# Layer 1's turned one-hot: the node number read out of PSUM by an operation of two tensors

## The chip, the core and the metric

The kernel runs on one core of one Trainium2 chip. The metric is the device time of one launch in microseconds (us). Of several launches the median is given. The engines are TensorE (PE, with its weight loads as PEld), VectorE (DVE), ScalarE (ACT), GpSimd (POOL) and SyncE (SP, which here only starts transfers). SBUF is the on-chip memory of 128 partitions, and PSUM is the memory into which TensorE writes its products.

## What is computed

Two graph layers run on 6250 nodes of 128 features and 200000 edges, which are sorted by their target node `dst`. Layer 0 is attention over the edges. Layer 1, the one that the change touches, is this:

```python
e_in = jnp.concatenate([x[src], x[dst]], axis=-1)
edge_new = relu(e_in @ We1 + be1) @ We2 + be2
agg = jax.ops.segment_sum(edge_new, dst, num_segments=N)
mesh_new = relu(concatenate([x, agg]) @ Wn1 + bn1) @ Wn2 + bn2
x = layernorm(x + x + mesh_new)
```

## The kernel before

The edges are cut into 196 chunks of 1024 (`NCH` chunks of `CH = P * J`, with P = 128 and J = 8). Since `dst` is sorted, the targets of a chunk lie in a window of `W` = 80 nodes. Buffers go round in 7 slots (`SLOTS`), and each loop body holds 7 chunks. Between the layers two tables are written to memory: `p_table` holds x @ We1's first half per node, and `r_table` the second half plus the bias. With them, layer 1 does the following for each chunk, in `layer1_round`:

- SP (L1531 to L1535, L1516) loads `dst_c` (the targets, one edge per partition and column), `dst_row` (the same 1024 targets as int32, repeated on 80 partitions, 4 KB in each), `r_win` (80 rows of `r_table`) and, three chunks ahead, `src_i`. The loads of a slot wait for `sum_full` of the chunk that used the slot before.
- POOL (L1574) starts 8 indirect gathers of 128 rows each from `p_table` into `msg[u]`. They wait for the same `sum_full`, so POOL can be up to six chunks ahead.
- DVE makes two one-hot matrices in `hots`. `hot` (L1677, 128 partitions x 8 x 80) says for each edge which node of the window it goes to, and takes its row of numbers 0 to 79 out of PSUM (`p_iota`). `hotT` (L1681, 80 partitions x 8 x 128) is the same matrix turned: partition w compares the 1024 targets, less the window's start, with its own number w, which stands in `node_c`, an SBUF column. The order of reading is turned too (`w (p j) -> w j p`): one element out of every 8, that is 32 bytes apart. Only in the last chunk it is `w (j p) -> w j p`, element after element. There is one `hotT` buffer, so it waits for `edge_full[1]`, the end of the last products that read it.
- PE (L1591, `edges`) multiplies `hotT` with `r_win` into `p_edge`, which gives each edge its target's row. It waits for `hotT_done`, and for the adds of the chunk before on `both_done`.
- DVE (L1691, `boths`) adds `p_edge` to the gathered `msg` in two halves, ACT (L1640) takes the ReLU, and PE (L1603, L1605, `sums`) multiplies `msg` with `hot` into `p_sum`, and counts edges into `p_count`. DVE (L1701 to L1705, `add`) adds both into `acc`.

In the step of chunk c, DVE does `hots(c+1)`, `boths(c)`, `add(c-1)`, and PE does `sums(c-1)`, `edges(c+1)`. This order is written out by hand. From the 15th of the 28 turns on, PE, ACT and DVE also do a block of the node MLP and the last layernorm in every turn (`hidden`, `mesh`, `moments`, `normal`). The same window holds for every chunk, so the round runs once.

Of the kernel before, what the change touches and what calls it, by code (L numbers as in the profile page):

```python
# [6 lines left out]
F32 = mybir.dt.float32  # L7
BF16 = mybir.dt.bfloat16
I32 = mybir.dt.int32
ALU = mybir.AluOpType  # L10
ACT = mybir.ActivationFunctionType
AX_X = mybir.AxisListType.X

P = 128
D = 128
FE = 32
J = 8
CH = P * J
HALF = CH // 2
W = 80  # L20
# [14 lines left out]
def gnn_kernel(nc, x, src, dst, edge_attr, edge_weight, node_vec, time_w, time_b, Wx, bx, Wq, bq, Wk, bk,  # L35
# [28 lines left out]
    with ExitStack() as whole:  # L64
        def sb(name, shape, dt=F32, ctx=whole):
            return ctx.enter_context(nc.sbuf_tensor(name, shape, dt))

        def sem(name, ctx=whole):
            return ctx.enter_context(nc.semaphore(name))

        def val(eng, v):
            return v if isinstance(v, int) else eng.snap(v)

        def again(eng, s, v):

            if not isinstance(v, int) or v > 0:
                eng.wait_ge(s, v)
# [4 lines left out]
        iota_row = sb("iota_row", [P, W])  # L82

        start_i = sb("start_i", [1, NCH], I32)
        start_b = sb("start_b", [P, NCH])
# [354 lines left out]
        def pick_block(e, group):  # L440

            return e.value_load(block_i[0:1, bass.ds(group, 1)], min_val=0, max_val=LAST_BLOCK - 1)

        def pick(e, index):

            return e.value_load(start_i[0:1, bass.ds(index, 1)], min_val=0, max_val=N)  # L446

        def shift(c, k):

            return c[0] + (c[1] + k) // SLOTS, (c[1] + k) % SLOTS  # L450

        def number(c):
            return c[0] * SLOTS + c[1]

        def is_last(c):
            return isinstance(c[0], int) and number(c) == NCH - 1

        def is_first(c):
            return isinstance(c[0], int) and number(c) == 0
# [5 lines left out]
        def gathered(c):  # L465

            return gathered_before(c) + (16 * J - (16 * SKIP if is_last(c) else 0))
# [21 lines left out]
        with ExitStack() as ctx:  # L489
# [37 lines left out]
            level, p_iota, p_tb = p_turn[3][:, 0:W], p_turn[3][:, W:2 * W], p_turn[3][:, 2 * W:2 * W + FE]  # L527
# [48 lines left out]
            fixed = sem("fixed0")  # L576
# [786 lines left out]
        with ExitStack() as ctx:  # L1363
# [5 lines left out]
            hot = [sb(f"hot{k}", [P, J, W], ctx=ctx) for k in range(SLOTS)]  # L1369

            dst_row = [sb(f"dst_row{k}", [W, CH], I32, ctx=ctx) for k in range(SLOTS)]
            node_c = sb("node_c", [W, 1], ctx=ctx)
            node_sq = sb("node_sq", [W, W], ctx=ctx)
            in_win = sb("in_win1", [P, J], ctx=ctx)
            counts = sb("counts1", [1, W], ctx=ctx)
# [8 lines left out]
            hotT = sb("hotT", [W, J, P], ctx=ctx)  # L1384
# [2 lines left out]

            p_count = ctx.enter_context(nc.psum_tensor("p_count", [1, J // 2 * W], F32))

            p_iota = ctx.enter_context(nc.psum_tensor("p_iota", [P, W], F32))  # L1390
            p_hid = ctx.enter_context(nc.psum_tensor("p_hid", [P, 512], F32))
            p_mesh = ctx.enter_context(nc.psum_tensor("p_mesh", [P, 512], F32))

# [4 lines left out]
            hot_done = sem("hot_done")  # L1398
            hotT_done = sem("hotT_done")
# [9 lines left out]
            fixed = sem("fixed1")  # L1409
# [70 lines left out]
            def normal(e, n):  # L1480
                n1 = val(e, n + 1)
                e.wait_ge(root_done, n1)
                e.reciprocal(rstd[:, :], std[:, :]).then_inc(rstd_done, 1)
                e.wait_ge(rstd_done, n1)
                e.wait_ge(out_done, val(e, n * 16 + 1))
                for k in range(GB):
                    op = e.tensor_scalar(o_rows[:, k, :], y[:, k, :], mv[:, k, 0:1], rstd[:, k:k + 1], ALU.subtract, ALU.mult)
                op.then_inc(o_done, 1)
# [6 lines left out]
            def layer1_round(r):  # L1495
# [3 lines left out]
                with ExitStack() as c2:  # L1499
                    block = c2.enter_context(nc.Block())  # L1500

                    def count(c):

                        return (c[0] + base) * SLOTS + c[1]
# [155 lines left out]
                    @block.vector  # L1660
                    def _(e):
                        def hots(c):

                            i, u = c
                            n = count(c)
                            n0, n1 = val(e, n), val(e, n + 1)
                            e.wait_ge(loaded[u], val(e, (i + base) * 48 + 48))
                            again(e, hot_done, n0)
                            if is_last(c):

                                e.memset(dst_c[u][:, 0:DUP // P], -1).then_inc(cut_done, 1)
                                e.memset(dst_c[u][0:DUP % P, DUP // P:DUP // P + 1], -1).then_inc(cut_done, 1)
                                e.memset(dst_row[u][:, 0:DUP], -1).then_inc(cut_done, 1)
                                e.wait_ge(cut_done, val(e, r * 3 + 3))
                            e.tensor_scalar(in_win[:, :], dst_c[u][:, :], start_b[:, bass.ds(number(c), 1)], None, ALU.subtract).then_inc(in_win_done, 1)  # L1675
                            e.wait_ge(in_win_done, n1)
                            e.tensor_tensor(hot[u][:, :, :], in_win[:, :].unsqueeze(2).broadcast_to([P, J, W]),  # L1677
                                            p_iota[:, :].unsqueeze(1).broadcast_to([P, J, W]), ALU.is_equal).then_inc(hot_done, 1)
                            again(e, edge_full[1], n0)
                            row_j = "w (j p) -> w j p" if is_last(c) else "w (p j) -> w j p"  # L1680
                            e.tensor_scalar(hotT[:, :, :], dst_row[u][:, :].rearrange(row_j, j=J), start_b[0:W, bass.ds(number(c), 1)], node_c[:, 0:1],  # L1681
                                            ALU.subtract, ALU.is_equal).then_inc(hotT_done, 1)

                        def boths(c):
                            i, u = c
                            n1 = val(e, count(c) + 1)
                            e.wait_ge(rows_in[u], val(e, gathered(c)))
                            for h in range(2):
                                e.wait_ge(edge_full[h], n1)
                                part = msg[u][:, 4 * h:4 * h + 4, :]  # L1690
                                e.tensor_tensor(part, part, p_edge[h][:, :, :], ALU.add).then_inc(both_done[h], 1)  # L1691

                        def add(c):
                            n = count(c)
                            n0, n1 = val(e, n), val(e, n + 1)
                            start = pick(e, number(c))
                            again(e, added, n0)
                            again(e, added2, n0)
                            e.wait_ge(sum_full, n1)
                            here = acc[:, 0, bass.ds(start, W)]  # L1700
                            e.tensor_tensor(here, here, p_sum[:, :], ALU.add).then_inc(added, 1)  # L1701
                            e.tensor_reduce(counts[:, :], p_count[:, :].rearrange("o (j w) -> o w j", w=W), AX_X, ALU.add).then_inc(counted, 1)  # L1702
                            e.wait_ge(counted, n1)
                            here = acc[0:1, 1, bass.ds(start, W)]
                            e.tensor_tensor(here, here, counts[:, :], ALU.add).then_inc(added2, 1)  # L1705

                        def step(c):
                            if not is_last(c):
                                hots(shift(c, 1))
                            boths(c)  # L1710
                            if not is_first(c):
                                add(shift(c, -1))

                        if at_first:
                            e.tensor_copy(p_iota[:, :], iota_row[:, :]).then_inc(fixed, 1)
                            e.tensor_tensor(node_sq[:, :], ident[0:W, 0:W], iota_row[0:W, :], ALU.mult).then_inc(fixed, 1)
                            e.wait_ge(fixed, 2)
                            e.tensor_reduce(node_c[:, :], node_sq[:, :], AX_X, ALU.add).then_inc(fixed, 1)
                            e.wait_ge(fixed, 3)
                        def step_grouped(c, k):  # L1720
                            step(c)
                            if c[1] == 5:
                                moments(e, k, pick_block(e, k))
                            elif c[1] == 6:
                                normal(e, k)

                        hots((0, 0))
                        if at_first:
                            e.sem_inc(y_done, 1)
                            e.sem_inc(o_done, 1)  # L1730
                            chunks(e, step, grouped=step_grouped)
                        else:
                            chunks(e, step)
                        add((TURNS - 1, SLOTS - 1))
                        if at_first:
                            moments(e, GROUPS, LAST_BLOCK)
                            normal(e, GROUPS)
# [70 lines left out]
```

## Time and profile before

| | us |
|---|---|
| median of 3 launches (range) | 5468.96 (5464.19 to 5470.43) |
| the profiled launch, its time | 5470.57 |
| its span, first to last instruction | 5468.9 |
| layer 1's gathers, first and last start | 3101.9 and 5413.4 |
| DVE busy / POOL busy in the whole span | 2418.7 (44%) / 3115.7 (57%) |
| PE busy, and the mean granted clock as a share of 2.4 GHz | 3752.5 (69%), 0.726 |

Each row of a trace view gives a start or a count, a duration, the engine, the line and the operation with its output and inputs. In square brackets, or behind the bar, stands how long the engine was idle before it and what is inferred to have ended that wait. Two names need care. Semaphore numbers are used again in layer 1 after layer 0 has given them back, so a wait that is really for `sum_full` shows as "DMA top_d<-qk_table". And "remote" means that no visible event was found at the moment at which the wait ended.

### The profile page before, as it was taken

Reading aid. Unit: us, or ns where it says so; the run is one execution under the profiler, and the core shown is the slowest. Engines: PE = TensorE matmul, PEld = TensorE weight load, DVE = VectorE, ACT = ScalarE, POOL = GpSimd, SP = SyncE. Lnnn points to the kernel's source line nnn. Section 1 sums busy time; section 2 is a strip of 40 time slices with the busy share of each in tenths; the row PEclk is TensorE's granted clock in tenths of the full one; section 3 lists DMA queues with packets and bytes.
Section 4 is the critical chain, followed back from the end, with each engine's and each line's share of the span. In section 5 each row is a group of like instructions: output and inputs, shape, how many; then the busy total and the mean of one; then the engine's idle time right before and its main releaser. Section 6 shows DMA issues by size and latency. Waiting matters only on the chain. (4 is left out here: it accounts for less than half of the span.)

```text
span 5468.9 us, 78480 instructions
## 1 busy us (share of the span) xinstructions
PE 3752.5 (69%) x21933; PEld 3211.3 (59%) x21934; DVE 2418.7 (44%) x5831; ACT 1503.1 (27%) x2324; POOL 3115.7 (57%) x3202
## 2 busy tenths in 40 slices
PE   5777677777777777777676656666666766766667
PEld 2666676666666666666675435445445554555455
DVE  2554455444544545554454523333333343433334
ACT  2444444444444444444443400000000010100001
POOL 5355555555555555555552566666666666666664
PEclk7777777777777787777777856666666667667667
DMA  4222222222222222222222322222222322322232
GB/s 123 59 52 52 51 52 51 51 53 52 52 52 50 53 52 52 53 50 53 52 52 60 103 69 78 75 76 75 77 76 76 78 78 77 81 79 79 78 81 53
DMA packets 418713, 357.79 MB, mean 65 GB/s; under 512 B 269651, under 2 KB 346347, under 8 KB 418572
## 3 DMA queue, kind: packets, MB, share of 16 engines
q0 software_dynamic: 100032, 205.87, 15.5%
q1 hardware_dynamic: 310220, 146.51, 10.7%
q10 hardware_dynamic: 8386, 4.57, 0.3%
q8 instruction: 28, 0.46, 0.0%
q14 instruction: 47, 0.39, 0.0%
HBM read 335.56 MB, written 21.04 MB: 65 GB/s over the span
## 5 line engine op out<-in xcount | busy, mean ns | idle before, releaser
L701 POOL DMA_INDIRECT he<-h_table,src_i x1563 | 1481.8, 948 | 1389.7 <-PE p_sum L767 918.6
L1574 POOL DMA_INDIRECT msg<-p_table,src x1563 | 1570.9, 1005 | 749.3 <-issue 455.0
L1591 PE MATMUL p_edge<-r_win,hotT 80*128 80x128 f32 x3136 | 593.1, 355 | 552.4 <-DVE msg L1691 277.7
L1591 PEld LDWEIGHTS p_edge<-r_win,hotT 80*128 80x128 f32 x3136 | 531.0, 259 | 720.1 <-issue 466.0
L1640 ACT ACTIVATE msg<-msg 128x1024 f32<-128x1024 f32 x196 | 207.0, 1056 | 1891.1 <-DVE msg L1691 1560.3
L1603 PE MATMUL p_sum<-hot,msg 128*128 128x80 f32 x3136 | 560.0, 354 | 238.2 <-DVE acc L1705 176.9
L1603 PEld LDWEIGHTS p_sum<-hot,msg 128*128 128x128 f32 x3136 | 540.4, 267 | 275.7 <-issue 224.0
L932 DVE SCALAR_TENSOR_TENSOR score<-other,p_score 128x320 f32<-128x320 bf16 x392 | 188.8, 487 | 1093.4 <-remote 1053.0
L828 ACT ACTIVATE heT<-p_turn 128x512 f32<-128x512 f32 x588 | 311.6, 597 | 1036.0 <-remote 975.9
L742 PEld LDWEIGHTS p_score<-qk_win,heT 128*128 128x128 f32 x3136 | 557.1, 239 | 0.0
L742 PE MATMUL p_score<-qk_win,heT 128*128 128x80 f32 x3136 | 543.7, 306 | 0.0
L1681 DVE TENSOR_SCALAR hotT<-dst_row,start_b,node_c 80x1024 f32<-80x1024 int32 x196 | 237.6, 1212 | 668.8 <-remote 610.6
L740 PE MATMUL p_score<-qk_two,heT 128*128 128x160 f32 x1568 | 474.3, 393 | 0.7 <-ACT heT L828 0.3
L765 PE MATMUL p_sum<-qk,he 128*128 128x80 f32 x1792 | 252.9, 272 | 239.6 <-issue 238.1
L767 PE MATMUL p_sum<-qk,rest 128*65 128x80 f32 x1792 | 269.0, 321 | 188.0 <-issue 187.9
L767 PEld LDWEIGHTS p_sum<-qk,rest 128*65 128x65 f32 x1792 | 233.1, 209 | 253.5 <-issue 253.3
L1701 DVE TENSOR_TENSOR acc<-acc,p_sum 128x80 f32 x196 | 46.6, 238 | 728.7 <-DMA top_d<-qk_table 462.7
L1605 PE MATMUL p_count<-hot,ones 128*1 128x320 f32 x784 | 353.2, 586 | 13.3 <-issue 13.1
L765 PEld LDWEIGHTS p_sum<-qk,he 128*128 128x128 f32 x1792 | 228.4, 194 | 213.6 <-issue 211.7
L740 PEld LDWEIGHTS p_score<-qk_two,heT 128*128 128x128 f32 x1568 | 327.1, 258 | 17.9 <-issue 3.2
L765 PE MATMUL p_sum<-prob,he 128*128 128x80 f32 x1344 | 194.7, 274 | 198.4 <-issue 196.9
L837 ACT ACT_TABLE_LOAD x193 | 247.6, 1283 | 225.2 <-issue 185.2
(192 smaller groups left out, 4997.8 us busy)
## 6 DMA issues: line engine op xcount, KB each, us to landing
dst_row<-in_dst_dram SPq DMA_DIRECT2D x196, 320.0 KB
feat<-in_edge_attr_dram SPq DMA_DIRECT2D x196, 128.0 KB
he<-h_table,src_i POOLq DMA_INDIRECT x1563
msg<-p_table,src POOLq DMA_INDIRECT x1563
qk_win<-qk_table SPq DMA_DIRECT2D x196, 40.0 KB
qk_two<-qk_table SPq DMA_DIRECT2D x392, 20.0 KB
r_win<-r_table SPq DMA_DIRECT2D x196, 40.0 KB
qk_table<-qk SPq DMA_DIRECT2D x13, 512.0 KB
```

The lines of the kernel that those rows point to most:

```text
L701: e.indirect_dma_start(out=he[u][:, j, 0:ROW], out_offset=None, in_=h_table[:, :], in_offset=bass.IndirectOffsetOnAxis(ap=src_i[u][:, j:j ...
L740: e.matmul(p_score[h][:, k:k + 2, :], heT2[:, pair * P:(pair + 1) * P], qk_two[u][:, :, :], start=True, stop=False)
L742: mm = e.matmul(p_score[h][:, j % 4, :], heT1[:, j * P:(j + 1) * P], qk_win[u][:, :], start=False, stop=(j % 2 == 1))
L765: e.matmul(p_sum[:, 0, :], he[u][:, j, 1:ROW], prob[:, j, :], start=(j == 0), stop=(j == J - 1))
L767: mm = e.matmul(p_sum[0:A2, 1, :], rest[u][:, j // 2, :, j % 2], prob[:, j, :], start=(j == 0), stop=(j == J - 1))
L828: e.activation(to, p_turn[q][:, :], ACT.Copy).then_inc(turn_done[q], 1)
L837: e.activation(prob[:, :, :], prob[:, :, :], ACT.Exp).then_inc(prob_done, 1)
L1574: e.indirect_dma_start(out=msg[u][:, j, :], out_offset=None, in_=p_table[:, :], in_offset=bass.IndirectOffsetOnAxis(ap=src_i[u][:, j:j + 1 ...
L1591: mm = e.matmul(p_edge[h][:, j % 4, :], hotT[:, j, :], r_win[u][:, :], start=True, stop=True)
L1603: e.matmul(p_sum[:, :], msg[u][:, j, :], hot[u][:, j, :], start=(j == 0), stop=(j == J - 1))
L1605: mm = e.matmul(p_count[:, :], ones[:, 0:1], hot[u][:, 4 * h:4 * h + 4, :].rearrange("p j w -> p (j w)"), start=(h == 0), stop=(h == 1))
L1681: e.tensor_scalar(hotT[:, :, :], dst_row[u][:, :].rearrange(row_j, j=J), start_b[0:W, bass.ds(number(c), 1)], node_c[:, 0:1], ALU.subtract ...
```

## The change

`node_c` in SBUF is gone. The PSUM tile of `p_iota` gets one more column, `p_node`, and the node numbers are written there once, before the first chunk. The `hotT` compare turns from a `tensor_scalar` with two scalar pointers (window start, node number) into a `scalar_tensor_tensor`: first tensor `dst_row` (SBUF), scalar the window's start, second tensor `p_node` (PSUM) repeated along the 1024 elements. It computes the same numbers. No instruction is added, removed or moved on any engine; 196 compares change their form, and one reduction its target.

```diff
-            node_c = sb("node_c", [W, 1], ctx=ctx)
...
-            p_iota = ctx.enter_context(nc.psum_tensor("p_iota", [P, W], F32))
+            p_nodes = ctx.enter_context(nc.psum_tensor("p_iota", [P, W + 1], F32))
+            p_iota, p_node = p_nodes[:, 0:W], p_nodes[0:W, W:W + 1]
...
-                            e.tensor_scalar(hotT[:, :, :], dst_row[u][:, :].rearrange(row_j, j=J), start_b[0:W, bass.ds(number(c), 1)], node_c[:, 0:1],
-                                            ALU.subtract, ALU.is_equal).then_inc(hotT_done, 1)
+                            e.scalar_tensor_tensor(out=hotT[:, :, :], in0=dst_row[u][:, :].rearrange(row_j, j=J), scalar=start_b[0:W, bass.ds(number(c), 1)],
+                                                   in1=p_node.unsqueeze(2).broadcast_to([W, J, P]), op0=ALU.subtract, op1=ALU.is_equal).then_inc(hotT_done, 1)
...
-                            e.tensor_reduce(node_c[:, :], node_sq[:, :], AX_X, ALU.add).then_inc(fixed, 1)
+                            e.tensor_reduce(p_node, node_sq[:, :], AX_X, ALU.add).then_inc(fixed, 1)
```

## Rows read from the trace of the kernel before

**Rows 1.** The page, part 1: busy us of each engine, share of the span

```profile
PE 3752.5 (69%) x21933; PEld 3211.3 (59%) x21934; DVE 2418.7 (44%) x5831; ACT 1503.1 (27%) x2324; POOL 3115.7 (57%) x3202
```

**Rows 2.** The page, part 5: busy us, mean ns of one | idle before, releasers

```profile
L701 POOL DMA_INDIRECT he<-h_table,src_i x1563 | 1481.8, 948 | 1389.7 <-PE p_sum L767 918.6
L1574 POOL DMA_INDIRECT msg<-p_table,src x1563 | 1570.9, 1005 | 749.3 <-issue 455.0
...
L1681 DVE TENSOR_SCALAR hotT<-dst_row,start_b,node_c 80x1024 f32<-80x1024 int32 x196 | 237.6, 1212 | 668.8 <-remote 610.6
```

**Rows 3.** Timeline, DVE and PE, 4185 to 4213 us: start, us, instruction [idle before]

```profile
4187.66 1.22 DVE L1681 TENSOR_SCALAR hotT<-dst_row,start_b,node_c 80x1024 f32<-80x1024 int32 x1
...
4199.86 1.20 DVE L1681 TENSOR_SCALAR hotT<-dst_row,start_b,node_c 80x1024 f32<-80x1024 int32 x1 [4.84 <-remote]
...
4192.66 3.78 PE L1591 MATMUL p_edge<-r_win,hotT 80*128 80x128 f32 x16
...
4199.70 2.25 PE L1605 MATMUL p_count<-hot,ones 128*1 128x320 f32 x4
4201.89 1.85 PE L1591 MATMUL p_edge<-r_win,hotT 80*128 80x128 f32 x14
...
4205.48 0.58 PE L1591 MATMUL p_edge<-r_win,hotT 80*128 80x128 f32 x1 [0.43 <-issue]
4210.44 2.82 PE L1603 MATMUL p_sum<-hot,msg 128*128 128x80 f32 x12 [4.37 <-DVE acc L1705]
```

**Rows 4.** Timeline, POOL, the same stretch: its single gathers

```profile
4186.25 0.94 POOL L1574 DMA_INDIRECT msg<-p_table,src  x1 [3.13 <-DMA top_d<-qk_table]
4187.50 1.50 POOL L1574 DMA_INDIRECT msg<-p_table,src  x1 [0.30 <-issue]
...
4196.80 0.94 POOL L1574 DMA_INDIRECT msg<-p_table,src  x1 [0.30 <-issue]
...
4200.54 1.35 POOL L1574 DMA_INDIRECT msg<-p_table,src  x1 [0.31 <-issue]
...
4209.86 0.94 POOL L1574 DMA_INDIRECT msg<-p_table,src  x1 [2.98 <-DMA top_d<-qk_table]
```

**Rows 5.** Timeline, POOL, 4625 to 4662 us

```profile
4625.05 0.94 POOL L1574 DMA_INDIRECT msg<-p_table,src  x1 [3.57 <-DMA top_d<-qk_table]
...
4627.55 1.42 POOL L1574 DMA_INDIRECT msg<-p_table,src  x1 [0.30 <-issue]
...
4648.74 1.06 POOL L1574 DMA_INDIRECT msg<-p_table,src  x1 [3.55 <-DMA top_d<-qk_table]
```

**Rows 6.** Windows: stretch, us; busy us (instructions) per engine; granted clock; DMA

```profile
3700.00:4000.00 300.00, 195.39 (x946) 148.57 (x945) 110.78 (x207) 26.95 (x26) 205.90 (x204) 0.65 0.29 77
...
4300.00:4600.00 300.00, 209.29 (x971) 155.23 (x969) 115.51 (x240) 29.25 (x31) 203.71 (x203) 0.69 0.30 79
```

**Rows 7.** Waits, 3110 to 5440 us: us in total, times, longest us

```profile
PE p_edge L1591 <- DVE msg L1691: 277.7, 43, 25.7
...
PE p_sum L1603 <- DVE acc L1705: 176.9, 50, 17.0
...
PE p_edge L1591 <- DVE hotT L1681: 85.8, 17, 9.4
```

**Rows 8.** The view of line 1681: duration ns min/median/max

```profile
L1681 DVE TENSOR_SCALAR hotT<-dst_row,start_b,node_c x196: 802/1204/1312, 3108.7 to 5434.1; 80x1024 f32<-80x1024 int32 x196
```

**Rows 9.** Timeline, DVE, the last chunk

```profile
5434.09 0.80 DVE L1681 TENSOR_SCALAR hotT<-dst_row,start_b,node_c 80x1024 f32<-80x1024 int32 x1
```

**Rows 10.** Groups of DVE by shape: busy us, mean ns of one

```profile
L936 DVE TENSOR_REDUCE top_j<-score 128x80 f32<-128x640 f32 x196 | 243.4, 1242 | 20.2
...
L1467 DVE SCALAR_TENSOR_TENSOR y_last<-x_rows,p_mesh 128x512 f32<-128x512 f32 x15 | 10.3, 687 | 18.9 <-issue 11.4 <-PE p_mesh L1451 7.6
...
L356 DVE TENSOR_REDUCE ends_a<-dst_a 65x3 f32<-65x3072 int32 x2 | 6.7, 3340 | 7.3 <-DMA dst_z<-in_dst_dram 7.3
...
L357 DVE TENSOR_REDUCE ends_z<-dst_z 1x1 f32<-1x1024 int32 x2 | 2.4, 1196 | 0.0
```

More of the change, by code:

```diff
@@ L1677, in hots @@
                             e.tensor_tensor(hot[u][:, :, :], in_win[:, :].unsqueeze(2).broadcast_to([P, J, W]),
-                                            p_iota[:, :].unsqueeze(1).broadcast_to([P, J, W]), ALU.is_equal).then_inc(hot_done, 1)
+                                            p_iota.unsqueeze(1).broadcast_to([P, J, W]), ALU.is_equal).then_inc(hot_done, 1)
                             again(e, edge_full[1], n0)
                             row_j = "w (j p) -> w j p" if is_last(c) else "w (p j) -> w j p"
-                            e.tensor_scalar(hotT[:, :, :], dst_row[u][:, :].rearrange(row_j, j=J), start_b[0:W, bass.ds(number(c), 1)], node_c[:, 0:1],
-                                            ALU.subtract, ALU.is_equal).then_inc(hotT_done, 1)
+                            e.scalar_tensor_tensor(out=hotT[:, :, :], in0=dst_row[u][:, :].rearrange(row_j, j=J), scalar=start_b[0:W, bass.ds(number(c), 1)],
+                                                   in1=p_node.unsqueeze(2).broadcast_to([W, J, P]), op0=ALU.subtract, op1=ALU.is_equal).then_inc(hotT_done, 1)
                         def boths(c):
@@ L1714, in _ @@
                         if at_first:
-                            e.tensor_copy(p_iota[:, :], iota_row[:, :]).then_inc(fixed, 1)
+                            e.tensor_copy(p_iota, iota_row[:, :]).then_inc(fixed, 1)
                             e.tensor_tensor(node_sq[:, :], ident[0:W, 0:W], iota_row[0:W, :], ALU.mult).then_inc(fixed, 1)
                             e.wait_ge(fixed, 2)
-                            e.tensor_reduce(node_c[:, :], node_sq[:, :], AX_X, ALU.add).then_inc(fixed, 1)
+                            e.tensor_reduce(p_node, node_sq[:, :], AX_X, ALU.add).then_inc(fixed, 1)
                             e.wait_ge(fixed, 3)
```

## The prediction, made before the changed kernel was run

> **What bounds the kernel now.** I read the page first. No engine is full: PE is busy 69% of the span, POOL 57%, DVE 44% [rows 1]. Layer 0 ends before 3100 us and the change does not touch it, so all that follows is layer 1: 196 chunks in about 2340 us, 11.9 us a chunk. The costliest groups [rows 2] show two things there. POOL's gather takes 1005 ns in the mean, where the same operation takes 948 ns in layer 0, and it still idles 749.3 us, of which 455.0 us are the 0.30 us between any two gathers. And DVE's compare `hotT` waits 610.6 us for something that the trace does not show.
>
> The timeline of two chunks explains the pattern. POOL starts 8 gathers at 4186.25, 8 more at 4196.80, and then idles 2.98 us until `sum_full` frees a slot at 4209.86 [rows 4]. So POOL is not what sets the pace: it is as far ahead as the slots allow, and waits for the consumers. The pair takes 23.61 us. PE and DVE have gaps in it too: `hotT` at 4199.86 comes after 4.84 us of "remote", and PE's sums at 4210.44 after 4.37 us [rows 3]. What ends these waits is a signal of PE's that comes some us after PE's last recorded matmul. I can't name the cause. What the windows do show is how stiff the pace is: between 3700 and 4000 us POOL issues 204 gathers, and between 4300 and 4600, where PE has the node MLP on top (busy 209.29 against 195.39 us, DVE 115.51 against 110.78), it issues 203 [rows 6]. 14 us more PE work and 5 us more DVE work in 300 us cost nothing that can be seen.
>
> **The change, part by part.** First the set-up: one 80x1 reduction writes to PSUM instead of SBUF, once. It costs nothing.
>
> Second, what it may give back: POOL's time. Inside each `hotT` one gather is long. The `hotT` at 4187.66 lies over the gather at 4187.50, which takes 1.50 us instead of 0.94, and the one at 4199.86 over the gather at 4200.54, 1.35 us [rows 3, 4]. While this compare runs, a gather's issue stands still. Over the layer that is 1563 x (1005 - 944) ns = 95 us (an undisturbed gather takes 0.94 us) [rows 2, 4]. The other DVE operations of the chunk, `hot` among them, read one tensor from SBUF and one from PSUM, and the neighbouring gathers at 0.94 us lie under them. So I expect the new form, which also has one input in each, to leave the gathers alone: mean 1005 to about 945 ns, 95 us of POOL busy time less. How much of that is time of the kernel? At most all of it, 95 us. At least nothing: from 4625.05 to 4648.74 the two chunks' gathers are stretched once, to 1.42 us, where the pair from 4186.25 is stretched twice, by 0.97 us in sum; yet the pairs take 23.69 and 23.61 us, and the wait for the slot grows from 2.98 to 3.55 us [rows 4, 5]. What POOL wins it waits for afterwards. I take the lower end, nothing.
>
> The Trainium skill (page "SBUF — State Buffer", section "Who interferes with whom") says that a `tensor_scalar` in a 2-port mode holds the port pair which VectorE shares with GpSimd, and that an operation with one SBUF input outside these modes does not. The stretched gathers agree. If POOL set the pace, that rule would give the 95 us; that is the first rival below.
>
> Third, what it costs: DVE's time. The lower bound is the nearest row of the new form: `scalar_tensor_tensor` with one input in SBUF and one in PSUM, 512 elements, takes 687 ns; 512 elements more at 0.96 GHz's one each (533 ns, the same step as between the reductions of 1024 and 3072 elements, (3340 - 1196) / 2048 = 1.05 ns each) make 1.22 us, the 1.20 us of today [rows 10, 8]. But that row reads element after element, and `hotT` reads every eighth. Two pairs of rows show what a strided read costs. The last chunk's `hotT` reads in order and takes 0.80 us, all others 1.20 [rows 9, 8]: since 0.80 us is too short for 1024 elements at 1.05 ns, today's form takes two at a time, so 0.40 us over 512 steps is 0.79 ns a step. And the reduction `top_j` reads 640 elements 320 bytes apart in 1242 ns, where 640 in order would take 1196 - 384 x 1.05 = 794 ns: 0.70 ns an element [rows 10]. In the new form there is one element a step, so 1024 steps pay: 1.22 + 1024 x 0.70 to 0.79 ns = 1.94 to 2.03 us. I take 2.0 us, since both strided rows say so, and keep 1.22 us as the other end. That is 0.8 us more a chunk, 157 us of DVE busy time, from 237.6 to about 395.
>
> The skill has a rule for each half: "VectorE: DVE Perf Modes", section "Why PSUM operands drop a tier", limits an fp32 operation with a PSUM operand to one element a cycle, and "SBUF — State Buffer", section "Door 1", says that each access which crosses to a new 16-byte line pays a penalty. The pair of 0.80 and 1.20 us agrees with both.
>
> Where does the 0.8 us lie? Queued behind `hotT` on DVE are `msg` and `add`; behind them wait PE's `edges` and ACT's ReLU. In the first chunk of the pair it is hidden: `hotT` ends at 4188.88, and PE starts the edges that read it at 4192.66 only. In the second, PE's counts end at 4201.95 and its edges start at 4201.89, right behind `hotT` (ends 4201.06) and the first half of `msg`: here the edges start 0.8 us later. But the last of them starts at 4205.48, and the next sums start only at 4210.44, after an `acc` that waits for the late signal [rows 3]. 4 us of slack take up 0.8. The cover is that late signal; without it the cost is a full 0.8 us in every second chunk, 78 us. Ends: the first chunk of the layer and the last few have no such cover, some 3 x 0.8 = 2 us.
>
> **The sum.** Profiled launch 5470.57, POOL 0, the compare hidden in the middle 0, ends +2: 5472.6. The profiled launch lies 1.6 us above the median of the launches, so **5471 us**.
>
> **The rivals.**
> (a) *POOL sets the pace after all* (faster). For it: every second chunk's gathers follow each other without a wait, so a shorter first burst starts the second one 0.56 us earlier, and the slot comes free 13.06 us after that start [rows 4]. Against it: the pair of rows 5, and the equal counts of rows 6. Full price -95 us, 5374; with the first burst's part alone, 98 pairs x 0.56 = -55, 5414. A partial gain that exceeds the hidden cost gives 5420 to 5458.
> (b) *The longer compare comes through* (slower). PE's edges were released by DVE 43 + 17 = 60 times [rows 7]. Where the sums follow right behind those edges, 0.8 us goes into the time; where they wait for `acc` (50 times) it does not. It decides from the point at which the late signal leaves less than 0.8 us. Full price 60 x 0.8 = +48, 5517; half of them +24, 5493; all second chunks +78, 5547.
> (c) *The change does not do what it says*: the new form is 1.22 us long, or gathers stay at 1005 ns. With 1.22 us there is no cost, and whatever POOL wins is left: 5375 to 5471. With stretched gathers and 2.0 us the case is the forecast or (b).
>
> **How the numbers follow.** What a measurement of this kernel can tell from no change is about 0.2%, 11 us, so "same" is 5458 to 5480. My forecast, both effects hidden: 0.38. Rival (b): 0.35. Rival (a) with the gaining part of (c): 0.27. The likeliest case's own range is 5460 to 5480. The range for 8 in 10 takes in (b) up to somewhat over its 60 waits and (a) down to between -55 and -95 us: 5400 to 5530. It leaves out the full 95 us and the full 78 us.
>
> **What would show it.** Right: the `hotT` group at 1.9 to 2.1 us as a SCALAR_TENSOR_TENSOR, its last one, which reads in order, near 1.2 us; the gathers of line 1574 at 945 ns in the mean with no 1.5 us ones; POOL's idle time before them up by about the 95 us that its busy time lost; 203 or 204 gathers in 300 us. Rival (a): the same gathers, but 206 or more in 300 us. Rival (b): PE's waits on DVE `hotT` and `msg` up in number and length, and 202 or fewer. The sum is wrong if the late signal itself depends on the stretched gathers or on when `hotT` runs, since I treat it as given.

## The result, and the profile after

| | us |
|---|---|
| median before, same comparison (range, 8 launches) | 5469.71 (5464.19 to 5474.79) |
| median after (range, 8 launches) | 5510.0 (5505.77 to 5522.73) |
| ratio after / before, with its 95% interval | 1.0077 (1.0066 to 1.0088) |
| the profiled launch after, and its span | 5497.67, 5496.0 |

The kernel became slower by 40 us, 0.8%. That lies inside the range and at the price of rival (b), not at the forecast of "no change". The profiled launch after is 12 us below the median of its kernel, and below all eight launches, so the traces differ by 27 us where the medians differ by 40. A third of the loss is in no trace.

The sizes of the single operations came out as forecast. The page of the changed kernel, part 1, against [rows 1]:

```profile
PE 3701.0 (67%) x21933; PEld 3178.8 (58%) x21934; DVE 2584.9 (47%) x5831; ACT 1504.2 (27%) x2324; POOL 3018.8 (55%) x3202
```

POOL's busy time fell by 96.9 us (95 forecast), DVE's rose by 166.2 (157 forecast). The groups of the same page, against [rows 2]:

```profile
L701 POOL DMA_INDIRECT he<-h_table,src_i x1563 | 1480.9, 947 | 1388.0 <-PE p_sum L767 927.8
L1574 POOL DMA_INDIRECT msg<-p_table,src x1563 | 1475.1, 944 | 879.6 <-issue 446.8
```

and the view of line 1681, durations in ns (min/median/max), against [rows 8]:

```profile
L1681 DVE SCALAR_TENSOR_TENSOR hotT<-dst_row,start_b,p_iota x196: 1271/2057/2123, 3103.0 to 5464.4; 80x1024 f32<-80x1024 int32 x196
```

The gathers take 944 ns (945 forecast): the compare no longer stretches any. POOL's idle time before them went from 749.3 to 879.6 us, 130 us more where about 95 were forecast: it waits for all that it won, and for more. `hotT` takes 2.06 us (2.0 forecast), and the one that reads in order, in the last chunk, 1.27 (1.2 forecast).

What was not forecast is the rhythm. Busy time of each engine in two of the windows of [rows 6]:

```profile
3700.00:4000.00 300.00, 194.15 (x930) 149.03 (x930) 132.68 (x209) 27.47 (x26) 189.94 (x202) 0.64 0.28 76
4300.00:4600.00 300.00, 188.58 (x924) 143.56 (x924) 132.07 (x235) 28.09 (x30) 184.39 (x196) 0.66 0.29 76
```

POOL issues 202 and 196 gathers in 300 us instead of 204 and 203. 202 or fewer was the sign of rival (b). The timeline of POOL shows how they now lie. These are the first gathers of four chunks in a row:

```profile
3842.70 0.94 POOL L1574 DMA_INDIRECT msg<-p_table,src  x1 [3.92 <-DMA top_d<-qk_table]
...
3854.87 0.94 POOL L1574 DMA_INDIRECT msg<-p_table,src  x1 [2.49 <-PE p_count L1605]
...
3864.85 0.95 POOL L1574 DMA_INDIRECT msg<-p_table,src  x1 [0.30 <-issue]
...
3878.46 0.94 POOL L1574 DMA_INDIRECT msg<-p_table,src  x1 [3.92 <-DMA top_d<-qk_table]
```

The distances are 12.17, 9.98 and 13.61 us. Three chunks take 35.76 us, 11.92 each. Before, two chunks took 10.55 + 13.06 = 23.61, 11.81 each [rows 4]. I call them the rhythm of two and the rhythm of three. Over the whole layer I counted, from the starts of the chunks' first gathers, the groups of three successive distances of 12.0 to 12.6, 9.8 to 10.6 and 13.2 to 14.2 us. There are 2 in the trace before, and 38 after (114 of 195 chunks). The same starts show where the time went. The first gather of layer 1 starts at 3094.9 instead of 3101.9, and from there to the last chunk's first gather 2343.6 us pass instead of 2308.9. These 34.7 us more are spread: 7.5 in the first quarter of the chunks, 3.5, 10.1 and 13.6 in the others. Less the 7.0 of the earlier start and 0.6 at the end, that is the 27 us between the two profiled launches.

The groups of three are not where most of that time went. The 114 chunks inside them take 11.94 us each in the mean, the other 81 take 12.14, and before, all 195 take 11.84. That puts 11 of the 34.7 us inside the groups and 24 outside. The second quarter, from 3676 to 4259 us, has 16 of the 38 groups and hardly a break, and loses the least, 3.5 us. The two quarters behind it, where the node MLP runs too, have 7 groups each and lose 23.7 us. In them stand all 8 distances of 14.2 us and more that the layer has behind its start. Before there was 1.

What happens inside the three chunks is in the timelines of DVE and PE from the same moment:

```profile
3841.72 2.04 DVE L1681 SCALAR_TENSOR_TENSOR hotT<-dst_row,start_b,p_iota 80x1024 f32<-80x1024 int32 x1 [13.33 <-remote]
3843.68 1.27 DVE L1691 TENSOR_TENSOR msg<-msg,p_edge 128x512 f32<-128x512 f32 x2
...
3848.30 2.09 DVE L1681 SCALAR_TENSOR_TENSOR hotT<-dst_row,start_b,p_iota 80x1024 f32<-80x1024 int32 x1 [1.31 <-PE p_edge L1591]
...
3857.57 2.09 DVE L1681 SCALAR_TENSOR_TENSOR hotT<-dst_row,start_b,p_iota 80x1024 f32<-80x1024 int32 x1 [1.20 <-PE p_edge L1591]
...
3877.50 2.04 DVE L1681 SCALAR_TENSOR_TENSOR hotT<-dst_row,start_b,p_iota 80x1024 f32<-80x1024 int32 x1 [12.10 <-remote]
...
3844.51 3.75 PE L1591 MATMUL p_edge<-r_win,hotT 80*128 80x128 f32 x16 [10.57 <-DVE msg L1691]
3848.05 3.54 PE L1603 MATMUL p_sum<-hot,msg 128*128 128x80 f32 x16
3851.52 2.29 PE L1605 MATMUL p_count<-hot,ones 128*1 128x320 f32 x4
3853.74 3.78 PE L1591 MATMUL p_edge<-r_win,hotT 80*128 80x128 f32 x16
...
3862.98 2.05 PE L1591 MATMUL p_edge<-r_win,hotT 80*128 80x128 f32 x16
3864.87 1.91 PE L1603 MATMUL p_sum<-hot,msg 128*128 128x80 f32 x16
3866.71 1.24 PE L1605 MATMUL p_count<-hot,ones 128*1 128x320 f32 x4
3880.28 2.05 PE L1591 MATMUL p_edge<-r_win,hotT 80*128 80x128 f32 x8 [12.34 <-DVE msg L1691]
```

At 3841.72 DVE has waited 13.33 us for the late signal. Then `hotT` and the first half of `msg` run, and PE starts its edges at 3844.51, 2.8 us after the signal, with the sums directly behind them at 3848.05. No slack stands between the edges and the sums, as it did at 4205.48 to 4210.44 in [rows 3]. The two `hotT` that follow are covered: the edges that read them start at 3853.74 and 3862.98, right behind the counts. Then PE's last recorded product ends at 3867.95, and PE and DVE stand still until the next late signal, just before 3877.50. POOL goes on with its gathers until 3874.54. So one long idle stretch of PE now stands in three chunks (12.34 us), where before two chunks had 4.37 us ahead of the sums [rows 3] and 1.5 us among the edges, the 0.43 of [rows 3] and this one:

```profile
4204.78 0.27 PE L1591 MATMUL p_edge<-r_win,hotT 80*128 80x128 f32 x1 [1.04 <-issue]
```

Part of it is given back: the third chunk's edges, sums and counts (2.05, 1.91, 1.24 us) run in about half the time of the first two's (3.75, 3.54, 2.29). The granted clock is 1.00 of 2.4 GHz from 3863 to 3868 us, and 0.50, which is 1.2 GHz, from 3844.5 to 3862. The waits of the layer say it in sum (against [rows 7]):

```profile
PE p_edge L1591 <- DVE msg L1691: 534.5, 64, 15.1
...
PE p_edge L1591 <- DVE hotT L1681: 113.2, 11, 33.6
PE p_sum L1603 <- DVE acc L1705: 43.2, 18, 9.0
```

Before, PE waited 277.7 us for `msg`, 85.8 for `hotT` and 176.9 for `acc`. The time that it spent waiting ahead of the sums has moved ahead of the edges, and grown.

### The profile page after: what moved, and what is told of

It is laid out like the page before. It is cut to its first block and busy times, and to the rows that moved or that the text cites. A ratio compares the mean times of both kernels' runs of the same rounds, so it can differ in the third digit from the quotient of the medians.

```text
span 5496.0 us, 78480 instructions
## 1 busy us (share of the span) xinstructions
PE 3701.0 (67%) x21933; PEld 3178.8 (58%) x21934; DVE 2584.9 (47%) x5831; ACT 1504.2 (27%) x2324; POOL 3018.8 (55%) x3202
## 5 line engine op out<-in xcount | busy, mean ns | idle before, releaser
L1574 POOL DMA_INDIRECT msg<-p_table,src x1563 | 1475.1, 944 | 879.6 <-issue 446.8
L1591 PE MATMUL p_edge<-r_win,hotT 80*128 80x128 f32 x3136 | 563.9, 351 | 695.2 <-DVE msg L1691 534.5
L1591 PEld LDWEIGHTS p_edge<-r_win,hotT 80*128 80x128 f32 x3136 | 517.5, 257 | 874.7 <-DVE hotT L1681 414.3
L1681 DVE SCALAR_TENSOR_TENSOR hotT<-dst_row,start_b,p_iota 80x1024 f32<-80x1024 int32 x196 | 403.4, 2058 | 890.7 <-remote 802.2
L1603 PE MATMUL p_sum<-hot,msg 128*128 128x80 f32 x3136 | 538.4, 342 | 144.9 <-issue 100.0
L1603 PEld LDWEIGHTS p_sum<-hot,msg 128*128 128x128 f32 x3136 | 522.5, 258 | 161.7 <-issue 149.6
L767 PE MATMUL p_sum<-prob,rest 128*65 128x80 f32 x1344 | 201.4, 321 | 130.0 <-issue 129.6
```

The lines of the kernel that those rows point to most:

```text
L767: mm = e.matmul(p_sum[0:A2, 1, :], rest[u][:, j // 2, :, j % 2], prob[:, j, :], start=(j == 0), stop=(j == J - 1))
L1574: e.indirect_dma_start(out=msg[u][:, j, :], out_offset=None, in_=p_table[:, :], in_offset=bass.IndirectOffsetOnAxis(ap=src_i[u][:, j:j + 1 ...
L1591: mm = e.matmul(p_edge[h][:, j % 4, :], hotT[:, j, :], r_win[u][:, :], start=True, stop=True)
L1603: e.matmul(p_sum[:, :], msg[u][:, j, :], hot[u][:, j, :], start=(j == 0), stop=(j == J - 1))
L1681: e.scalar_tensor_tensor(out=hotT[:, :, :], in0=dst_row[u][:, :].rearrange(row_j, j=J), scalar=start_b[0:W, bass.ds(number(c), 1)], in1=p_ ...
```

## The experiments

Three theories came to stand against each other. **Length**: the 0.8 us of `hotT` come through where no slack covers them. **Rhythm**: without the stretched gathers the chunks fall into the rhythm of three, whatever the compare's length. **Pacing of POOL**: what helped before was that POOL was held up a little, so a pause anywhere on it would give the time back.

The expectations below were written as the work went on and number the theories. Theory 1 is Length. Theory 2 is that POOL sets the pace, so that the freed gathers are worth up to their 95 us. Before the first four runs only these two stood. Theory 3 is Pacing, and theory 4 is Rhythm, which came last, before the runs g0 to g4. The times in the first four expectations are meant for the first chip, and only their distance from 5470 can be compared.

Each kernel was compared with the kernel before on its own chip. The chips differ: the kernel before takes 5470 to 5478 us on two of them and 5551 to 5563 on the others, so only ratios and differences on one chip are set side by side. The ratios are worked out from all the launches and not from the two medians, so they can differ from the quotient of the medians by 0.1%. The kernel before was traced only on chips of the first kind (5470 to 5478 us), so its rhythm on the others is inferred from e3 and f4.

In `e1_new_in_order`, `e2_old_in_order` and `f3_in_order_with_pauses`, and nowhere else, the targets reach PE in another order than the edges' gathers, so their edges get wrong rows of `r_table`. The number and size of all instructions are the same.

**The new form, read in order** (`e1_new_in_order`). It keeps the undisturbed gathers and takes the 0.8 us away.

```diff
-                            row_j = "w (j p) -> w j p" if is_last(c) else "w (p j) -> w j p"
+                            row_j = "w (j p) -> w j p"
```

> The changed kernel, but the compare reads its 1024 targets in the order of memory in every chunk, as the last chunk does. Left out: the turn of the order, so edges are matched with the wrong targets; the amount of work is the same. Both theories expect the compare at 1.27 us (the changed kernel's last one) and the gathers undisturbed at 944 ns, so against the kernel before (1.20 us, gathers 1005 ns) nearly only the stretch of the gathers is gone. Theory 1, the length of the compare decides and the gathers' relief is worth nothing: 5460 to 5480 us. Theory 2, the relief is worth up to its 95 us and the longer compare cost up to 135 us in the changed kernel: 5375 to 5450 us.

**The old form, read in order** (`e2_old_in_order`): the same edit in the kernel before. The compare gets shorter, and with it the time for which it holds up a gather.

> The kernel before, with the same reading in the order of memory. Left out: the turn of the order, so edges are matched with the wrong targets; the work is the same. The compare falls from 1.20 to 0.80 us and still stretches a gather, by less (0.80 us in place of 1.20 in which a gather stands still, mean about 980 ns). Theory 1, in its form that the kernel has slack of about 0.8 us on that path: 5460 to 5475 us, no gain. Theory 1 with a constant slope of 40 us for 0.85 us: about 5450. Theory 2: 5420 to 5440, since the gathers win too.

**The old form and 0.8 us more on DVE** (`e3_old_plus_0p8`): a copy out of PSUM ahead of each `hotT`, under which alone no gather is long. With it the compare falls a little differently on the gathers, and their mean rises from 1005 to 1021 ns, 24 us over the layer.

```diff
+                            e.tensor_copy(spare[:, :, :], p_iota[:, :].unsqueeze(1).broadcast_to([P, J, W]))
```

> The kernel before, its compare untouched (1.20 us, two elements at a time, gathers stretched), with one more VectorE operation of 0.8 us ahead of it that reads PSUM alone and writes a spare tile. Added work, nothing left out. Theory 1: the length of this step decides, so as slow as the changed kernel, 5495 to 5520 us. Theory 2: slower than the changed kernel by the relief that is missing here, 5550 us or more.

**The new form, read in order and written with a stride** (`e4_new_write_strided`): all targets are right again, and the stride has moved from the input (32 bytes) to the output (512 bytes).

```diff
-                            e.scalar_tensor_tensor(out=hotT[:, :, :], in0=dst_row[u][:, :].rearrange(row_j, j=J), ...
+                            to, read, shape = hotT[:, :, :].rearrange("w j p -> w p j"), "w (p j) -> w p j", [W, P, J]
+                            e.scalar_tensor_tensor(out=to, in0=dst_row[u][:, :].rearrange(read, j=J), ...
```

> The changed kernel, the same numbers computed, but the targets are read in the order of memory and the result is written to every 128th element (512 bytes apart), so that hotT comes out in its old layout. If only strided reads cost, the compare takes 1.2 to 1.3 us and the time is that of e1 (theory 1: 5460 to 5480 us; theory 2: 5375 to 5450). If strided writes cost as strided reads do, the compare takes 2.0 us and the time is that of the changed kernel, 5500 to 5520 us.

The four ran on one chip, where the kernel before takes 5556.86 us. "Threes" is the count of groups of three, as above.

| | us | ratio (95%) | `hotT` ns | gather ns | threes |
|---|---|---|---|---|---|
| e1, new form in order | 5571.65 | 1.0033 (1.0020 to 1.0045) | 1274 | 944 | 46 |
| e2, old form in order | 5571.85 | 1.0029 (1.0017 to 1.0040) | 820 | 960 | 30 |
| e3, old form + 0.82 us | 5565.03 | 1.0023 (1.0012 to 1.0033) | 822 more | 1021 | 3 |
| e4, new form, strided output | 5583.78 | 1.0053 (1.0037 to 1.0068) | 1959 | 944 | 44 |

The groups of e2, from its page:

```profile
L1574 POOL DMA_INDIRECT msg<-p_table,src x1563 | 1500.2, 960 | 858.9 <-issue 450.3
...
L1681 DVE TENSOR_SCALAR hotT<-dst_row,start_b,node_c 80x1024 f32<-80x1024 int32 x196 | 160.8, 820 | 955.1 <-remote 876.1
```

e2 is the telling one. It saves 77 us of DVE time and 71 us of POOL time against [rows 2], adds nothing anywhere, and is 15 us slower. Neither a cost of length nor a gain of POOL's can do that. That also ends theory 2 for this kernel. e1 says the same of the new form: at nearly the old length (1.27 instead of 1.21 us) it still loses 15 us. e3 is the other half: 161 us more of DVE work with the gathers still stretched cost 8 us by the medians and 13 by the ratio, and the rhythm stays that of two. So length alone makes neither the loss of e1 and e2 nor all of e4's 27 us.

**The changed kernel again, and pauses on POOL**. `f1_new_again` is the changed kernel. `f2_new_with_pauses`, `f3_in_order_with_pauses` and `f4_old_with_pauses` add to the changed kernel, to e1 and to the kernel before a piece of work on POOL that nobody reads, behind the sixth gather of each chunk; it takes 0.54 to 0.56 us, about what a stretched gather took more.

```diff
+                                if j == 5:
+                                    again(e, paused, val(e, count(c)))
+                                    e.sem_inc(passed, 1)
+                                    e.memset(idle[:, :], 0.0).then_inc(paused, 1)
```

> The changed kernel once more, beside the others of this group on one chip, since the kernel before took 5470 us on the first chip and 5557 us on the second. Theory 1 (the compare's length is all, slope about 0.25% for 0.8 us as in e3): 1.002 to 1.003 times before. Theory 3 (the gathers' stretch helps, so that taking it away costs 0.3% as in e1, and the 0.8 us cost 0.2 to 0.4% more): 1.005 to 1.008.

> The changed kernel with one GpSimd memset of 128x512 elements (0.52 us in the profile of before) behind the sixth gather of every chunk. Nothing left out. It gives the gathers a pause of the length of the stretch that the change took away. Theory 3: about half of the loss is undone, 0.2 to 0.4% faster than f1. Theory 1: no difference to f1 (within 0.1%), or slower by part of 100 us if GpSimd mattered.

> The kernel of e1 (new compare, targets read in the order of memory: 1.27 us, wrong targets, same amount of work) with the same pauses of 0.52 us. Theory 3: back at the kernel before, 0.999 to 1.001 times. Theory 1, with e1's 0.33% put down to its 0.07 us longer compare or to noise: unchanged at 1.003.

> The kernel before with the same pauses of 0.52 us on top of the stretched gathers. Theory 3, with pauses that help whatever their place and number: faster than before, 0.996 to 0.999. If only the pause that falls together with the compare helps, or one pause a chunk is enough: same, 1.000. Theory 2 (GpSimd sets the pace): slower by up to 100 us, 1.018.

On this chip the kernel before takes 5551.45 us.

| | us | ratio (95%) | gather ns | threes |
|---|---|---|---|---|
| f1, the changed kernel | 5582.74 | 1.0053 (1.0039 to 1.0067) | 946 | 43 |
| f2, changed, pauses | 5579.94 | 1.0043 (1.0028 to 1.0058) | 947 | 34 |
| f3, changed and in order, pauses | 5571.96 | 1.0034 (1.0022 to 1.0046) | 947 | 32 |
| f4, before, pauses | 5539.57 | 0.9971 (0.9962 to 0.9981) | 1007 | 1 |

The change costs less here (31 us) than on the first chip (40 us), though of the same sign. The pauses bring neither the rhythm of two nor the time back: f2 is not clear of f1 (1.0043 and 1.0053, with intervals that overlap), and f3 (1.0034) repeats e1 (1.0033). So the theory that any hold-up on POOL would do falls. To the kernel before they give 12 us (0.9971). The pacing theory alone had expected that (0.996 to 0.999), so what of it is true for the old kernel, and why not for the new one, is open.

**A longer pause, and another lock** (`g0_old_itself`, `g1_new_with_lock`, `g4_old_long_pauses`). g0 is the kernel before. g1 tests whether it is the lock itself: behind each `hotT` of the changed kernel DVE copies 640 elements from SBUF to SBUF, an operation that should hold a gather up as the old compare did. g4 has a pause of 0.97 us in the kernel before.

```diff
+                            e.tensor_copy(spare[:, :], x1T[:, 0:640])
```

> The kernel before, unchanged, as an experiment of its own, so that its trace from a slower chip can be read beside the others. Every theory: 0.999 to 1.001 times before. Theory 4 (the change broke a rhythm of two chunks, gathers' starts 10.5 and 13.1 us apart, 23.65 us for two, and put one of three in its place, 12.2, 10.0 and 13.7, 35.9 to 36.0 us for three) expects the rhythm of two here too, with GpSimd waiting for a slot before about 106 of 195 chunks, and not the 130 to 135 of the new compare on such chips.

> The changed kernel with one VectorE copy of 128x640 fp32, SBUF to SBUF, behind every new compare; it writes a spare tile. Added work of about 0.5 us (640 elements, two at a time), nothing left out. If such a copy makes GpSimd's gathers stand still as the old compare did, their mean rises from 944 to 970 ns or more. Theory 4, with the lock at this moment as what keeps the rhythm of two: the rhythm of two is back, and in spite of 0.5 us more work the time is not above f1's, 1.000 to 1.004 times before. Theory 1 (only VectorE's length counts, 0.25% for 0.8 us): 0.15% more than f1, 1.006 to 1.008.

> The kernel before with GpSimd memsets of 128x1024 elements (about 1.05 us) behind the sixth gather of every chunk, double f4's. Nothing left out. If the gain of f4 (0.29%) grows with the pause as long as GpSimd still waits for slots (it waited 232 us in f4, and 0.5 us more a chunk are 100 us): 0.990 to 0.996 times before. If f4 had what there is to have: 0.996 to 0.999. If GpSimd becomes the bound (8 gathers 10.0 + 1.4 of pause + 0.5 of stretch = 11.9 us, the present pace): 1.005 or more.

The kernel before takes 5478.02 us here.

| | us | ratio (95%) | gather ns | threes |
|---|---|---|---|---|
| g0, the kernel before | 5476.13 | 0.9997 (0.9986 to 1.0007) | 1005 | 3 |
| g1, changed, with the copy | 5530.43 | 1.0095 (1.0075 to 1.0115) | 1148 | 0 |
| g4, before, long pauses | 5457.44 | 0.9955 (0.9939 to 0.9970) | 1008 | 0 |

g0 shows that the rhythm of two belongs to the kernel and not to one launch. In g1 the rhythm of three is gone, but the one of two has not come back. The distances are irregular (10.0, 10.0, 18.5, 13.4, 15.2 and so on), and the layer is slower still. Its groups of gathers and copies come first, then three gathers of its timeline of POOL, and the compares and copies beside them in that of DVE:

```profile
L1575 POOL DMA_INDIRECT msg<-p_table,src x1563 | 1793.8, 1148 | 609.5 <-issue 471.6 <-DMA top_d<-qk_table 104.9 <-PE p_count L1606 25.1
L1684 DVE COPY spare<-hT 128x640 f32<-128x640 f32 x196 | 93.8, 479 | 0.0
```

```profile
3861.95 2.29 POOL L1575 DMA_INDIRECT msg<-p_table,src  x1 [8.78 <-DMA top_d<-qk_table]
3864.54 0.95 POOL L1575 DMA_INDIRECT msg<-p_table,src  x1 [0.30 <-issue]
...
3868.29 2.96 POOL L1575 DMA_INDIRECT msg<-p_table,src  x1 [0.30 <-issue]
...
3862.94 0.48 DVE L1684 COPY spare<-hT 128x640 f32<-128x640 f32 x1
...
3867.95 2.08 DVE L1682 SCALAR_TENSOR_TENSOR hotT<-dst_row,start_b,p_iota 80x1024 f32<-80x1024 int32 x1 [1.35 <-PE p_edge L1592]
3869.96 0.47 DVE L1684 COPY spare<-hT 128x640 f32<-128x640 f32 x1
```

With a copy of 0.48 us single gathers are longer by 1.35 and 2.02 us, and all of them by 1563 x (1148 - 944) ns = 319 us, 1.6 us a chunk. The hold-up begins before the copy does: undisturbed, the gather of 3868.29 would have ended at 3869.23, and the copy starts only at 3869.96. So it is with 159 of the 185 long gathers of this trace. Each of the 185 starts after the compare ahead of the copy has started, and ends 0.82 us after the copy. The same compare without a copy behind it holds no gather up (944 ns in the changed kernel), so the copy that stands in the queue behind it does so already while the compare runs. So g1 is no fair copy of the old hold-up (95 us), and it leaves open what a hold-up of the old size at the old place would do. g4, the version that beats both kernels, is 20 us faster than the kernel before. It is the kernel before with useless work on POOL. Its long gather waits are down to a third: POOL waits over 0.35 us before 46 of 195 chunks, against 109 in g0, 97 us in sum against 290.

**The stride moved to PE** (`h1_new_pe_strided`): `hotT` is kept in the order of `dst_row`, so DVE reads and writes in order, and PE loads its weights from it with a stride. All numbers are those of the changed kernel.

```diff
-            hotT = sb("hotT", [W, J, P], ctx=ctx)
+            hotT = sb("hotT", [W, CH], ctx=ctx)
...
-                                    mm = e.matmul(p_edge[h][:, j % 4, :], hotT[:, j, :], r_win[u][:, :], start=True, stop=True)
+                                    lhs = hotT[:, :].rearrange("w (j p) -> w j p", j=J) if is_last(c) else hotT[:, :].rearrange("w (p j) -> w j p", j=J)
+                                    mm = e.matmul(p_edge[h][:, j % 4, :], lhs[:, j, :], r_win[u][:, :], start=True, stop=True)
```

> The new compare, computed rightly and nothing left out: it reads the targets and writes hotT in the order of memory (1.27 us, gathers undisturbed), and TensorE takes its weights from every eighth element of hotT in place of 128 in a row. This is e1 with the right numbers. If the 0.33% of e1 come from the undisturbed gathers and the rhythm of three chunks, and weight loads don't mind the stride (mean 255 to 260 ns as in f1): 1.002 to 1.004 times before. If e1's loss came from its wrong targets: 1.000. If strided weight loads are slower on TensorE: above 1.005, with longer weight loads in the profile.

It takes 5601.18 us against 5562.92, ratio 1.0063 (1.0050 to 1.0076). First the view of its line 1681, then the edges with the sums behind them in its timeline of PE:

```profile
L1681 DVE SCALAR_TENSOR_TENSOR hotT<-dst_row,start_b,p_iota x196: 1270/1276/1279, 3166.2 to 5574.6; 80x1024 f32<-80x1024 int32 x196
```

```profile
4130.98 4.18 PE L1592 MATMUL p_edge<-r_win,hotT 80*128 80x128 f32 x16 [8.59 <-DVE msg L1691]
4134.95 3.54 PE L1604 MATMUL p_sum<-hot,msg 128*128 128x80 f32 x16
...
4628.88 4.08 PE L1592 MATMUL p_edge<-r_win,hotT 80*128 80x128 f32 x16
...
4633.69 1.91 PE L1604 MATMUL p_sum<-hot,msg 128*128 128x80 f32 x16
```

The compare is short (1.28 us), but 16 edge products take 4.18 us beside sums of 3.54, where after they take 3.75 beside the same 3.54. That is at the lower clock (granted 0.50), where the stride costs PE 0.43 us. At the higher one it costs far more: the edges at 4628.88 (granted 0.87) take 4.08 us ahead of sums of 1.91, where after they take 2.05 beside the same 1.91. In this trace 189 of the 196 chunks have edges of 4.1 to 4.2 us, whatever the clock. Over the layer the edges keep PE busy for 814.8 us, against 571.7 in f1 (on another chip), which is 243 us more. Nothing is won. So h1's time says nothing on e1's 15 us. What it does show is that with right targets and a short compare the trace has 33 groups of three, so the rhythm doesn't need e1's wrong targets. Whether these had a part in the 15 us of e1 and e2 was not tested.

## Why the prediction was right and wrong

**The cost of the new form: right.** 2.06 us instead of 2.0. Both strided rows [rows 8 to 10] that it was worked out from hold, and e1 confirms the split: 1274 ns in order, so the stride costs 2057 - 1274 = 783 ns over 1024 elements, 0.76 ns each (0.70 to 0.79 forecast).

**The gathers: right.** 944 ns, 96 us of POOL's time. The rule of the Trainium skill ("SBUF — State Buffer", section "Who interferes with whom") agrees with this trace: 1005 to 944 ns.

**"What POOL wins it waits for afterwards", the term "POOL 0": this is the step that failed most.** POOL did wait for all that it won, but its idle time rose by 130 us for 97 us won. I bounded this term by 0 and a gain of 95 us and gave no reason that shut out a loss. There was a loss: e1 and e2, with the gathers freed wholly or for the most part and a compare of 1.27 and 0.82 us, lose 15 us each (with wrong targets, whose part was not tested). The bound below nothing was missing.

**"4 us of slack take up 0.8", the term "hidden in the middle 0": right in size for most of the 157 us, by a reason that did not hold.** The 157 us cost 8 to 16, as the next paragraph adds up. But the slack in [rows 3] was taken from the two-chunk rhythm and carried over to the changed kernel. In the rhythm of three it isn't at that place: PE's sums wait for `acc` 18 times instead of 50, and its edges for DVE 75 times instead of 60. The last sentence of the prediction named this (the sum is wrong if the late signal depends on the stretched gathers), but gave it neither price nor chance.

**Rival (b): right time, by luck.** Its full price, 48 us, is near the 40 measured. But the length alone measured 8 us (e3), or 12 and 16 us where e4 and the changed kernel are set against e1 (5583.78 - 5571.65 on one chip; 31.3 - 14.8 from two chips), of 157 us put in. With pauses, on one chip, it is 8 us (f2 and f3). The intervals of e1 and e4 overlap, so each of these is rough. The larger part of the loss on those chips, 15 us of 27 to 31, comes with the freed gathers at any length. Most of the 0.8 us is hidden after all; on this the forecast held better than the rival. On the first chip the parts were not measured. The range held because it took in this rival, and not because the sum was right: the forecast of 5471 is 39 us short, and its own range of 5460 to 5480 was missed.

**What decides the rhythm.** Over all traces the groups of three go with the gathers and not with the length: 30 to 46 in every kernel whose gathers take 944 to 960 ns (compare of 0.82, 1.27 or 2.06 us, with or without pauses), 0 to 3 in every kernel at 1005 ns or more. Single distances of 12.0 to 12.6 us say the same, 38 to 65 in the former and 5 to 16 in the latter, so it doesn't hang on how the groups were counted. That the stretch is what holds the rhythm of two is so far shown as a regularity. How it does so is open, and g1 speaks against the simple form (any hold-up by DVE's copy brings it back). How much time the rhythm itself costs is not shown: in the changed kernel's trace a third of the loss lies inside the groups of three, g1 is slower without any, and e3 with 3 groups takes 12.03 us a chunk where e2 with 30 takes 12.04. Open too is why PE's signal comes some 8 us after its last recorded matmul: in the trace before, the product that gives `sum_full` ends at 4201.95 and the gathers that wait for it start at 4209.86 [rows 3, 4]. The semaphore events in the traces add one thing: the late signals come in a bunch. In the trace before, `sum_full` and the two `edge_full` of the next edges rise at 4209.07, 4209.16 and 4209.25, and in the one after, `edge_full[1]` and `sum_full` rise at 3877.47 and 3877.67, though the products end 2.9 us apart. That the pauses help the old kernel was measured twice (0.9971, 0.9955), and its reason is open.

## What to carry to other kernels

Where several engines wait for each other in a ring of buffers, an operation made shorter or freed of a conflict can change the rhythm of the ring, and the kernel can lose by it (15 us here, as much as 0.8 us more in each of 196 chunks cost); so bound a freed stall below nothing too, and ask whether a slack read from the trace belongs to the present rhythm. Before a two-input form replaces a one-input one, count its strides: the part that was paid once for two elements is then paid for each. Moving a stride to the output costs nearly as much as the stride on the input (1959 and 2057 ns, against 1274), and moving it to PE's weight loads cost more (243 us of PE's time for 153 us of DVE's).

## What the runs showed of the hardware

A strided write cost nearly as much as a strided read: 1024 elements took 1274 ns in order, 2057 read 32 bytes apart, and 1959 written 512 bytes apart (e4), so the stride on the output cost 685 ns to the input's 783. The rule on crossing lines in the Trainium skill ("SBUF — State Buffer", section "Door 1") agrees with both. With PE's weights read 32 bytes apart, 16 edge products took 4.1 to 4.2 us at either clock, instead of 3.75 at 1.2 GHz and 2.05 at 2.4 (h1 against the changed kernel). The old compare held a gather up by 0.4 to 0.6 us for its 1.2 us in the rows shown [rows 3, 4], and by 0.9 us at most. Of the 170 gathers over 1.1 us in that trace, 83 end 0.1 us after it and 87 end 0.8 us after it. An SBUF-to-SBUF copy of 0.48 us held gathers up by 1.6 us a chunk (g1), from the start of the compare in front of it on, which by itself holds none. Work of 0.54 or 0.97 us a chunk on an engine that was waiting anyway made the kernel before 0.3 and 0.45% faster (f4, g4).
